# First pair rows of a recommender tower made by transposes of spread copies, an earlier turn slot, and reordered row loads

**Profile.** The page is one execution under the profiler, slowest core; times in us unless marked ns, Lnnn a source line. Parts: engine busy times, 40 slices in busy tenths (PEclk is TensorE's granted clock), DMA queues, the critical chain, the costliest instruction groups (busy, mean ns, idle before and its releaser), DMA issues.

```text
span 1321.5 us, 14003 instructions
## 1 busy us (share of the span) xinstructions
PE 1181.7 (89%) x5048; PEld 372.8 (28%) x5048; DVE 1115.9 (84%) x533; ACT 844.0 (64%) x887; POOL 918.6 (70%) x582
## 2 busy tenths in 40 slices
PE   0697989999898989999899999999899999999998
PEld 0222222323222222223222223222222222222343
DVE  0077979999899989999899989999799989999810
ACT  0266748685767757686757767686657767687432
POOL 7766887787877878777787877787787778544200
PEclk9998998999999999999899999999899999999999
DMA  2424354362436354363536354452535354543100
GB/s 48 149 86 128 137 167 163 105 225 88 151 108 185 141 178 151 112 217 88 157 106 184 137 180 149 144 189 85 183 107 159 134 182 148 173 153 104 39 7 1
DMA packets 85554, 176.65 MB, mean 134 GB/s; under 512 B 17800, under 2 KB 64648, under 8 KB 69340
## 3 DMA queue, kind: packets, MB, share of 16 engines
q1 hardware_dynamic: 69100, 171.52, 37.6%
q0 software_dynamic: 16384, 4.23, 3.7%
HBM read 156.28 MB, written 19.41 MB: 133 GB/s over the span
## 4 chain that ended last, share of the span: by engine, by line
PE 34%; DVE 24%; DMA 20%; issue 11%; SPq 6%; POOL 3%; ACT 2%; DVEq 0%; ACTq 0%
PE acc L499 27%; DVE slot L409 22%; DMA rep_a<-rows_dram 11%; DMA rep_b<-rows_dram 5%; SPq L247 3%; POOL emb L345 3%; SPq L217 2%; DMA rows_dram<-x0t 2%; DVE z L419 2%; PE s_ps L594 1%; PE tr L477 1%; ACT x0t L613 1%; DMA emb<-in_tbl,ids_sb 1%; PE x_ps L492 1%; PE tr L594 1%
## 5 line engine op out<-in xcount | busy, mean ns | idle before, releaser
L499 PE MATMUL acc<-slot,w_sb 128*64 128x512 f32 x3840 | 889.3, 607 | 64.1 <-DVE slot L409 64.1
L345 POOL DMA_INDIRECT emb<-in_tbl,ids_sb x512 | 485.6, 948 | 152.4 <-issue 147.3
L499 PEld LDWEIGHTS acc<-slot,w_sb 128*64 128x64 f32 x3840 | 262.1, 139 | 675.4 <-issue 423.5
L366 POOL TENSOR_TENSOR pool_prod<-s_sb,rep_b 128x4096 f32<-128x4096 f32 x32 | 286.7, 8960 | 112.5 <-PE acc L499 87.1
L409 DVE TENSOR_TENSOR slot<-x_ps,rep_a 128x2048 f32<-128x2048 f32 x128 | 286.8, 2283 | 19.9 <-ACT x_ps L684 19.8
L409 DVE TENSOR_TENSOR slot<-x_ps,rep_b 128x2048 f32<-128x2048 f32 x128 | 286.7, 2281 | 0.0
L675 ACT ACTIVATE s_sb<-x_sb 32x1024 f32<-32x1024 f32 x256 | 270.1, 1055 | 4.2
L409 DVE TENSOR_TENSOR slot<-s_ps,rep_a 128x2048 f32<-128x2048 f32 x98 | 220.9, 2282 | 59.1 <-ACT rep_a L626 58.5
L409 DVE TENSOR_TENSOR slot<-tr,rep_a 128x2048 f32<-128x2048 f32 x62 | 140.3, 2286 | 57.5 <-DMA rep_a<-rows_dram 53.1
L366 POOL TENSOR_TENSOR pool_prod<-s_sb,rep_a 128x2048 f32<-128x2048 f32 x32 | 146.7, 4584 | 58.4 <-issue 50.2
L499 PE MATMUL acc<-pool_prod,w_sb 128*64 128x512 f32 x768 | 177.4, 597 | 2.3 <-POOL pool_prod L366 2.3
(11 more groups left out here) (65 smaller groups left out, 279.6 us busy)
## 6 DMA issues: line engine op xcount, KB each, us to landing
rep_b<-rows_dram SPq DMA_DIRECT2D x64, 1024.0 KB, 6.6
rep_a<-rows_dram SPq DMA_DIRECT2D x62, 1024.0 KB, 9.2
rows_dram<-x0t SPq DMA_DIRECT2D x128, 128.0 KB, 3.2
emb<-in_tbl,ids_sb POOLq DMA_INDIRECT x512
partner<-rows_dram SPq DMA_DIRECT2D x60, 96.0 KB
partner<-rows_dram SPq DMA_DIRECT2D x30, 128.0 KB
partner<-rows_dram SPq DMA_DIRECT2D x60, 64.0 KB
partner<-rows_dram SPq DMA_DIRECT2D x60, 32.0 KB
```

The source lines that it names most:

```text
L345: nc.gpsimd.indirect_dma_start(emb[i % 2][:, m, :], None, tables[m][:, :], bass.IndirectOffsetOnAxis(ap=ids_sb[:, i % IDS, m:m + 1], axis= ...
L366: nc.gpsimd.tensor_tensor(pool_prod[layer][:, :, :, :], s_sb[layer][:, :, :].unsqueeze(2).broadcast_to([P, 2, n, CH]), rep_tiles(s, t, n), ...
L499: last = nc.tensor.matmul(bank[H * c:H * c + H, :], weight, moving[:, c, :], start=start, stop=stop)
```

**Timings so far.**

| | before |
|---|---|
| median of 3 runs | 1322.67 us |
| the profiled execution's own time | 1323.28 us |
| its span | 1321.5 us |
| TensorE matmul busy | 1181.7 us (89%) |
| VectorE busy | 1115.9 us (84%) |
| GpSimd busy | 918.6 us (70%) |
| ScalarE busy | 844.0 us (64%) |
| chain that ended last: TensorE, VectorE, DMA | 34%, 24%, 20% |
| chain: DMA of rep_a, of rep_b; SyncE's queue at L247 | 11%, 5%; 3% |

**Task.**

```python
# embeddings: e[b, m, d] = tbl_m[ids[b, m]], B=2048, M=32, D=16, f32
x0 = xk = e; outs = []
for W in (W0, W1, W2):          # W: (32, hk_1, 64); hk_1 = 32, 64, 64
    xk = relu(einsum('bmd,bhd,mhk->bkd', x0, xk, W))
    outs.append(sum(xk, axis=2))
h = concatenate([concatenate(outs, axis=1), dense_ctx], axis=1)
h = maximum(h @ W_top1 + b_top1, 0)
h = maximum(h @ W_top2 + b_top2, 0)
y = h @ W_top3
```

**Modification.** Three things change.

- Step 0: instead of transposing fields and picking rows with 0/1 matmuls, VectorE and ScalarE copy the gathered values (batch row on the partition) into spread-out order in the idle buffer `rep_a[2]`; then 8 transposes of 128 x 128 give each of the four window tiles and each of the two sets of pattern rows. `picks`, `fields`, `keep_fields` and 29 small VectorE copies of the identity go.
- The transposes of a later tile (`TURN_IN_SECOND`) come ahead of slot 2 instead of slot 3 in the run of layer 2, in 13 of its 14 places.
- In `turned_rows` the two transfers of `rep_a` are issued ahead of the pattern rows; all pattern rows, of even and odd steps, come in 16 transfers of 32 KB instead of 7 of 32 to 128 KB.

```diff
--- before.py
+++ after.py
@@ -35,7 +35,7 @@
          2: (("x", 0, 2), ("x", 2, 2), ("x", 4, 2), ("x", 6, 2), ("s", 0, 2), ("s", 2, 2))}
 X_SLOTS = 4
 TURN_IN_FIRST = {1: (1, 0)}
-TURN_IN_SECOND = {s: (s // 2 + 1, 5 if s == 2 else 3) for s in range(2, STEPS - 2, 2)}
+TURN_IN_SECOND = {s: (s // 2 + 1, 5 if s == 2 else 2) for s in range(2, STEPS - 2, 2)}
 IDS = 4
 F1, F2 = 512, 256
 NB = B // CH
@@ -68,7 +68,8 @@
 
 PARTNER_BLOCKS = tuple((g, lo, hi, shift) for g in range(P // QUAD)
                        for lo, hi, shift in ((0, g, 0), (g, P // QUAD, 1)) if lo < hi)
-PICKS = ROWS + P
+SINGLE_BLOCKS = tuple((g, i, i + 1, int(i >= g)) for g in range(P // QUAD) for i in range(QUAD // FB))
+PATTERN_COPIES = 3 * (P // QUAD) - 1
 SECOND_TILE_LEAD = 28
 
 
@@ -131,11 +132,15 @@
         s_ps = ps("s_ps", [P, 2, CH])
         tr = ps("tr", [P, 2, CH])
         partner_ps = [s_ps if s == 0 else tr for s in range(STEPS)]
-        partner_total = [16 * len(PARTNER_BLOCKS) * max(0, s - 1) for s in range(STEPS)]
-        fields = [of[0:M, :, :] for of in (x_sb[2], s_sb[2])]
-        picks = relu01[0:M, :, :].rearrange("p b d -> p (b d)")[:, 0:PICKS]
-        tile_banks = [[x_ps[:, c, :] for c in range(2)], [tr[:, c, :] for c in range(2)],
-                      [x_ps[:, c, :] for c in range(2)], [bank[:, :] for bank in acc]]
+        partner_total = [16 * len(SINGLE_BLOCKS) * max(0, s - 1) for s in range(STEPS)]
+        half_d = D // 2
+        rows_e = flat[2][:, 0:ROWS * half_d]
+        partner_e = [flat[2][:, (ROWS + P * h) * half_d:(ROWS + P * (h + 1)) * half_d] for h in range(2)]
+        def halves(bank):
+
+            return [bank[:, c, :] for c in range(2)]
+
+        tile_banks = [halves(x_ps), [bank[:, :] for bank in acc]] * 2
         squares1 = relu2[0:M, :, :].rearrange("p b d -> p (b d)")[:, COLS:2 * COLS]\
             .rearrange("p (c n) -> p c n", c=2)
         squares_of = [squares1 if s == 1 else squares for s in range(STEPS)]
@@ -146,9 +151,8 @@
         w0_in = sem("w0_in")
         w0_summed = sem("w0_summed")
         ident_made = sem("ident_made")
-        picks_made = sem("picks_made")
-        fields_turned = sem("fields_turned")
-        fields_kept = sem("fields_kept")
+        rows_spread = sem("rows_spread")
+        partner_spread = [sem(f"partner_spread{h}") for h in range(2)]
         tile_shown = sem("tile_shown")
         gathered = [sem(f"gathered{q}") for q in range(2)]
         transposed = sem("transposed")
@@ -194,6 +198,18 @@
                            offset=(ROWS * (s % DRAM_STEPS) + QUAD * lo + FB - shift) * COLS,
                            ap=[[QUAD * COLS, hi - lo], [COLS, FB], [1, COLS]])
 
+        def spread_partner(copy, h, gs):
+
+            of = emb[0][:, :, h:D:2]
+            to = partner_e[h].rearrange("p (g i u e) -> p g i u e", g=P // QUAD, i=QUAD // FB, u=FB)
+            for g in gs:
+                if g:
+                    copy(to[:, g, 0:g, :, :].rearrange("p i u e -> p (i u) e"), of[:, 0:FB * g, :])\
+                        .then_inc(partner_spread[h], 1)
+                by_block = of[:, FB * g:M, :].rearrange("p (i u) e -> p i u e", u=FB)
+                copy(to[:, g, g:, 1:FB, :], by_block[:, :, 0:FB - 1, :]).then_inc(partner_spread[h], 1)
+                copy(to[:, g, g:, 0, :], by_block[:, :, FB - 1, :]).then_inc(partner_spread[h], 1)
+
         @block.sync
         def _(sp):
             def load_ids(i):
@@ -227,7 +243,9 @@
             def load_a(s, g):
 
                 t, n = GROUPS[g]
-                if s >= NA:
+                if s == 2:
+                    sp.wait_ge(partner_shown, 2)
+                elif s >= NA:
                     sp.wait_ge(slot_full, x_slots_end(2, s - NA) + g + 1)
                 sp.dma_start(rep_a[s % NA][:, t:t + n, :], windows(s, t, n)).then_inc(rep_a_in[s % NA][g], 16)
 
@@ -243,7 +261,7 @@
                 if s > 2:
                     sp.wait_ge(partner_shown, s)
                     sp.wait_ge(squared, s)
-                for g, lo, hi, shift in PARTNER_BLOCKS:
+                for g, lo, hi, shift in SINGLE_BLOCKS:
                     sp.dma_start(partner[QUAD * g + FB * lo:QUAD * g + FB * hi, :, :]
                                  .rearrange("p c n -> p (c n)"), partner_rows(s, lo, hi, shift))\
                         .then_inc(partner_in, 16)
@@ -252,9 +270,9 @@
 
                 store_rows(2 * i)
                 sp.wait_ge(rows_stored[0], 16 * ROWS_DMAS * (i + 1))
-                load_partner(2 * i)
                 for g in range(len(GROUPS)):
                     load_a(2 * i, g)
+                load_partner(2 * i)
                 store_rows(2 * i + 1)
 
             def store_z01(i):
@@ -340,7 +358,9 @@
                 if i >= 2:
                     pool.wait_ge(transposed, i - 1)
                 if i == 2:
-                    pool.wait_ge(fields_turned, 2)
+                    pool.wait_ge(rows_spread, M // FB + 1)
+                    for h in range(2):
+                        pool.wait_ge(partner_spread[h], PATTERN_COPIES)
                 for m in ms:
                     nc.gpsimd.indirect_dma_start(
                         emb[i % 2][:, m, :], None, tables[m][:, :],
@@ -425,21 +445,15 @@
                     dve.wait_ge(z2_stored, 32 * j)
                 nc.vector.tensor_reduce(z2[:, :], relu2[:, :, :], AX.X, ALU.add).then_inc(z2_summed, 1)
 
-            def copy_pick(of, at, n):
-
-                nc.vector.tensor_copy(picks[:, of:of + n], ident[0:M, at:at + n]).then_inc(picks_made, 1)
-
-            dve.wait_ge(ident_made, 2)
-            nc.vector.tensor_copy(picks[:, 0:P].rearrange("p (j n u) -> p j n u", j=M // FB, u=FB),
-                                  ident[0:M, 0:M].rearrange("p (j u) -> p j u", u=FB).unsqueeze(2)
-                                  .broadcast_to([M, M // FB, QUAD // FB, FB])).then_inc(picks_made, 1)
-            copy_pick(P, 0, FB)
-            for g, lo, hi, shift in PARTNER_BLOCKS:
-                for i in range(lo, hi):
-                    at = ROWS + QUAD * g + FB * i
-                    copy_pick(at + shift, FB * i, FB - shift)
-                    if shift:
-                        copy_pick(at, FB * i + FB - 1, 1)
+            dve.wait_ge(gathered[0], 16 * M)
+            evens = emb[0][:, :, 0:D:2]
+            by_row = rows_e.rearrange("p (r e) -> p r e", e=half_d)
+            for n in range(QUAD // FB):
+                nc.vector.tensor_copy(by_row[:, 0:P, :].rearrange("p (j n u) e -> p j n u e", n=QUAD // FB, u=FB)
+                                      [:, :, n, :, :],
+                                      evens.rearrange("p (j u) e -> p j u e", u=FB)).then_inc(rows_spread, 1)
+            nc.vector.tensor_copy(by_row[:, P:ROWS, :], evens[:, 0:FB, :]).then_inc(rows_spread, 1)
+            spread_partner(nc.vector.tensor_copy, 1, range(P // QUAD))
             dve.wait_ge(w0_in, 16 * 3)
             nc.vector.tensor_tensor(w0_sb[:, :, :], w0_sb[:, :, :], w0_swap_sb, ALU.add).then_inc(w0_summed, 1)
             for s in range(2):
@@ -478,19 +492,11 @@
                                                    of[:, P * j + half:P * (j + 1):2], ident[:, :])
                 last.then_inc(transposed, 1)
 
-            def turn_fields(half, banks):
-
-                of = emb[0][:, :, :].rearrange("p m d -> p (m d)")
-                for k in range(D // 2):
-                    last = nc.tensor.transpose(banks[k // DC][0:M, P * (k % DC):P * (k % DC + 1)],
-                                               of[:, 2 * k + half:M * D:D], ident[:, :])
-                last.then_inc(fields_turned, 1)
-
-            def pick(half, at, banks):
-
-                for c in range(2):
-                    last = nc.tensor.matmul(banks[c], picks[:, at:at + P], fields[half][:, c, :],
-                                            start=True, stop=True)
+            def turn_rows(of, at, banks):
+
+                for k in range(half_d):
+                    last = nc.tensor.transpose(banks[k // DC][:, P * (k % DC):P * (k % DC + 1)],
+                                               of[:, at * half_d + k:(at + P - 1) * half_d + k + 1:half_d], ident[:, :])
                 return last
 
             def pair_tile(bank, weight, moving, start, stop):
@@ -541,22 +547,18 @@
                     last.then_inc(slot_used, 1)
 
             pe.wait_ge(ident_made, 2)
-            pe.wait_ge(gathered[0], 16 * M)
-            turn_fields(0, [x_ps[:, c, :] for c in range(2)])
             transpose(0, 0)
-            pe.wait_ge(picks_made, 2 + M // FB * (P // QUAD) + sum(hi - lo for _, lo, hi, shift in PARTNER_BLOCKS if shift))
-            pe.wait_ge(fields_kept, 2)
-            pick(0, ROWS, [s_ps[:, c, :] for c in range(2)]).then_inc(partner_shown, 1)
-            pick(0, 0, tile_banks[0]).then_inc(tile_shown, 1)
+            pe.wait_ge(rows_spread, M // FB + 1)
+            for t in range(2):
+                turn_rows(rows_e, t, tile_banks[t]).then_inc(tile_shown, 1)
```

(32 more changed lines are left out.)

**Estimate beforehand.** VectorE was taken to set the pace, stopping mainly for rep_a (53.1 us in all). 28 us from the loop plus 6 from the start make 34, less about 2 of small losses: 1290 us, range 1262 to 1318.

**Effect.** Change in run time: -0.36%.

The changed kernel takes 1316.86 us (median of 18 runs, 1313.16 to 1321.68) beside 1321.88 us before (18 runs): ratio 0.9964, 95% interval 0.9950 to 0.9977. That is 5 us, where 32 were forecast.

The account below looks back on a forecast made before the run.

Parts of the forecast that it names:

- the gain that carried the forecast: In the steady loop: the product of each turn starts sooner, 28 us of the 34 us summed.
- the 4.67 us that SyncE spends on pattern rows ahead of `rep_a`: SyncE in an even turn: the new order takes these 4.67 us of transfers out of `rep_a`'s way.
- about 2 us a turn over 14 turns: Even turns: first layer-0 product starts near 641 instead of 642.75 us, which gives 28 us.
- The split: Pattern rows on SyncE, now behind `rep_a`: 16 issues at 0.67 us take 10.7 us, shown at about 641.
- The earlier transposes: Loop: transposes one slot sooner bring 1.94 us of TensorE work, part of `rep_a` coming about 6.5 us sooner.
- The start: Picks at 44.08 to 70.47 us: transposes begin the first layer near 59 us; 6 of 11 us counted.
- The rival named: Each turn: last of 16 pattern transfers lands 8 us after issue, 2.8 us lost, 1355 us; slower had 0.10.

**Why the prediction was wrong.**

**The main cause.** The change holds a gain of about 37 us and a loss of about 35 us that cancel, beside some 8 us of the start. With the new start alone the kernel took 1314.3 us; with 16 transfers instead of 7 added, still ahead of `rep_a`, 1277.08 us; with the earlier slot as well, 1281.94 us, the intervals of the two ratios overlapping; and with `rep_a` moved ahead of the pattern rows, which makes it the full change, 1316.86 us. So the reordering gives back what the split gains. With the pattern rows first, ScalarE's copies of them run while `rep_a` lands, and in the even turn followed in all three traces (its product starts at 642.75 us before, 633.54 in the full change, 612.73 with the pattern rows first) the product starts 21.63 us after the issue of `rep_b`; behind `rep_a` the pattern rows land last, the copies still follow, and it starts after 24.05 us. That 1316.86 us still lies within the 1262 to 1318 us that were stated is luck: parts of nearly 40 us cancelled, and the gain that carried the forecast isn't there.

**Where the prediction put the gain.** It took the 4.67 us that SyncE spends on pattern rows ahead of `rep_a`, in the chain of waits, for time that a new order gives back. `rep_a` was indeed asked for 4.15 us sooner (10.50 instead of 14.65 us after the issue of `rep_b`). But the product needs both loads, and so do the squares that TensorE starts the layer with, which are made of the pattern rows after another copy. The wait for `rep_a` fell from 53.1 to 5.3 us, and waits of 32.6 and 17.3 us for the pattern rows took its place. With all but one block of pattern rows left out in most even steps, and their traffic gone too, the kernel took 1269.97 us: what `rep_a` had gained was there, behind the pattern rows.

**The failed step: "about 2 us a turn over 14 turns".** In the turn followed, the product's start was nearly as forecast, 1.38 us sooner (24.05 instead of 25.43 us after `rep_b`) where 1.75 was estimated. Luck had a part in that: the issues of the pattern rows took 5.63 us and not the 10.7 counted, while the loads were asked for 0.57 us later after `rep_b` and not the 1.94 us sooner that the earlier transposes were to bring. And 0.82 us of the 1.38 is a wait for the layer's input, earlier in the turn (at 622.50 us), that the new slot removed; the stop at the product itself shrank only from 4.77 to 4.29 us.

The failure lies behind it: a pair of steps takes 73.80 us instead of 73.60, so nothing of the gain is kept. It is given back in the odd step of each pair, which the forecast took to be untouched. Over the 13 pairs from 220 us on, the product comes 1.15 us sooner in even steps (23.66 instead of 24.81 us after the issue of `rep_b`, on average) and 1.6 us later in odd ones (23.55 instead of 21.94; with the pattern rows first, 21.88). In the odd step after the turn followed, VectorE waits twice for TensorE, waits that the same step of the kernel before does not have:

```profile
647.58 4.49 DVE L429 TENSOR_TENSOR slot<-s_ps,rep_a 128x2048 f32<-128x2048 f32 x2 [0.76 <-PE acc L505]
652.72 4.49 DVE L429 TENSOR_TENSOR slot<-x_ps,rep_a 128x2048 f32<-128x2048 f32 x2 [0.65 <-PE acc L505]
```

The squares come late on TensorE. It begins them 1.03 us after the product starts, while before they began 0.60 us ahead of the product at 642.75:

```profile
642.15 1.22 PE L499 MATMUL acc<-squares,w_own_sb 32*64 32x512 f32 x4 [1.91 <-ACT squares L646]
```

TensorE's waits for the squares, before and after (with the pattern rows first they are 2.8 us in all):

```profile
PE acc L499 <- ACT squares L646: 22.7, 8, 6.7
PE acc L505 <- ACT squares L642: 34.4, 11, 7.7
```

VectorE's waits for TensorE rose from 2.6 to 11.0 us in all, and those for the layer's input from 19.8 to 25.8 us. That the late squares are what makes the odd steps late is read from these rows and was not isolated by a run.

The clock differs too. The 8 us that follow the product's start, in the kernel before, the full change, and the one with the pattern rows first (columns: stretch, its length, busy us and instructions of PE, PEld, DVE, ACT and POOL, granted clock, DMA share, GB/s):

```profile
643.00:651.00 8.00, 6.27 (x20) 1.85 (x20) 7.96 (x4) 7.89 (x9) 6.17 (x7) 0.58 0.22 46
```

```profile
633.00:641.00 8.00, 6.43 (x16) 1.77 (x18) 7.46 (x4) 7.91 (x10) 5.89 (x7) 0.58 0.30 74
```

```profile
612.00:620.00 8.00, 5.07 (x24) 1.26 (x22) 5.65 (x3) 7.87 (x10) 5.87 (x8) 1.00 0.67 182
```

In the first two TensorE had just stood still (1.91 and 1.73 us before, 3.06 us in the full change), and 0.58 is mostly the lower level, 1.2 GHz. With the pattern rows first it stays at 2.4 GHz, though TensorE stands still for 0.95 and 1.98 us in these 8 us, and the four matmuls of the squares take 1.07 instead of 1.97 us. Over the steady loop the granted clock is 0.98 before and in the full change, and 1.00 with the pattern rows first. In the full change it falls in only 6 of the 13 pairs, while the odd step is late in all of them, so the clock alone doesn't explain the late odd steps; what it costs by itself was not isolated.

**The split was priced as a cost.** The prediction charged 16 issues at the 0.67 us of the 7, 10.7 us. Measured, they take 5.35 to 5.63 us. SyncE's issues of pattern rows, before and after (count: ns least/median/most):

```profile
L247 SPq DMA_DIRECT2D partner<-rows_dram x210: 291/622/788, 107.5 to 1163.9; - x105
```

```profile
L265 SPq DMA_DIRECT2D partner<-rows_dram x480: 268/295/1292, 102.1 to 1156.0; - x160
```

And the data lands sooner: in front of `rep_a`, 16 transfers are complete 7.0 us after the first issue (601.60 to 608.63), 7 took 12.75 us (627.25 to 640.00). That `rep_a` was late before was the work of these slow pattern rows more than of their issue: it landed 10.8 us after its issue at 631.97, and 5.7 us after it where 16 transfers went ahead. The packets in the traces show it; those of the pattern rows have 4096 bytes, those of `rep_a` 8192. Counted are the packets that start in each microsecond from the first issue on (from 627.2 us before, from 619.9 in the full change, from 601.5 with the pattern rows first, from 632.0 with 7 transfers behind `rep_a`):

```
microsecond              0  1  2  3  4  5  6  7  8  9 10 11 12 13
before        4096 B     0  7 17 20 14 23 17  8  8  7  4  3  0
              8192 B     0  0  0  0  0 12 23 30 29 24 32 41 41
full change   4096 B     0  0  0  0  0  0 26 32 28 30 12  0  0
              8192 B     0 31 54 53 48 52 18  0  0  0  0  0  0
pattern first 4096 B     1 23 24 24 21 26  9  0  0  0  0  0
              8192 B     0  0  0  0  0  0  7 39 52 48 45 32
7 behind      4096 B     0  0  0  0  0  0 12 26 19 20 18 12 12  9
              8192 B     0 35 49 54 49 52 17  0  0  0  0  0  0  0
```

Before, a tail of pattern packets lasts through six microseconds of `rep_a`. In the full change the pattern packets start only when `rep_a` is nearly through. With 16 in front they are nearly through before it begins. That the tail is not `rep_a`'s doing is seen where the 7 transfers go behind it: with next to no packet of `rep_a` beside them they still take eight microseconds, and the 16 in the same place five. The packets' own times say how many are under way at once, on average over a microsecond: 16.2 of `rep_a`, 7.7 to 7.8 of the 16 transfers behind it, and from the third microsecond on 1.5 to 3.2 of the 7.

For transfers like these the Trainium skill has a rule (page "DMA: Bandwidth & Descriptors", section "Why a DMA increments its semaphore by 16 and not by 1"): a transfer runs on as many engines, counted from the lowest-numbered, as the largest number up to 16 that divides the slowest dimension larger than one on both sides. By that page, as an estimate, a transfer of four blocks (outer dimension 4 in DRAM) would use 4 engines and one of a single block (8 rows) 8, so that the most loaded engine would carry 168 KB with 7 transfers and 64 KB with 16. The trace agrees so far as it goes: 7.7 to 7.8 packets at once with 16 transfers and 1.5 to 3.2 with 7. Which engine a packet ran on isn't in the traces, so that the engines are the cause is not shown here.

**The earlier transposes** were counted at 1.94 us. In the turn followed, ScalarE's copy comes sooner but the stores of the rows lie behind 2 MB of `rep_b`. The first store is issued at 611.89 us, and its packets start from 616 us on, when those of `rep_b` thin out. So the first load that waits for the stores is issued 10.50 us after `rep_b`, where it was 9.93 us before. With the slot put back, pattern rows first, the kernel took 1277.08 instead of 1281.94 us, again with intervals that overlap.

**The start.** The transposes had the right mechanism, and 59 us for the first layer was too late (52.84). Of 17.6 us about 7 come through to the second `z01` sum, 6 were forecast; the start alone is worth 8.5 us. The prediction had step 1's rows from DRAM as the brake. VectorE does wait 4.71 us for them at 60.17 us, but the brake is GpSimd's gathers: with fewer gathers ahead of its first product, the wait of 6.40 us for that product turned into one of 9.66 us for the second tile's gathers, and the time stayed, 1317.16 us.

**The rival named** (the last of 16 transfers lands 8 us late, 1355 us) fits another kernel than the one it was named for: `rep_a` first with 7 transfers took 1347.45 us, and there the rows came 8.7 us after the last issue. In the full change, with 16, it was 5.9 us.

**What to carry to other kernels.**

When two loads feed one instruction, price both to their landing and through what must still happen to each: here the one with more work behind it (a copy and the squares) had to go first, even if the other one ends the wait in the profile. A load that lands late may be late because of the transfer ahead of it; look at when that one's packets end, not at how long its issue takes. And measure the parts of a mixed change one by one: this one of 0.4% held parts of nearly 3% in either direction.

**What the runs showed of the hardware.**

Pattern rows of the same 512 KB took 5.35 us of SyncE's issue in 16 transfers and 4.67 us in 7: the single-block issue took 295 ns at the median, the mix of one to four blocks 622 ns. In front of `rep_a`, the 16 were complete 1.7 us after the last issue, the 7 8.1 us after it. Behind `rep_a`, 7.7 to 7.8 packets of the 16 were under way at once and, from the third microsecond on, 1.5 to 3.2 of the 7, beside 16.2 of a 1 MB load.
